# Attention block on one core: values of two head pairs in one stretch every second round

**Trace summary.** The page is one execution under the profiler, slowest core; times in us unless marked ns, Lnnn a source line. Parts: engine busy times, 40 slices in busy tenths (PEclk is TensorE's granted clock), DMA queues, the critical chain, the costliest instruction groups (busy, mean ns, idle before and its releaser), DMA issues.

```text
span 1146.2 us, 32975 instructions
## 1 busy us (share of the span) xinstructions
PE 1136.6 (99%) x9553; PEld 934.8 (82%) x9553; DVE 902.8 (79%) x3537; ACT 1021.5 (89%) x3076; POOL 858.4 (75%) x1691
## 2 busy tenths in 40 slices
PE   8999999999999999999999999999999999999998
PEld 7788887888888888888888888888888888877887
DVE  8877777777778778777777777777777787887996
ACT  7988898888989898898989888988889898988997
POOL 6997978878787878787887878788787878784220
PEclk9999999999999999999999999999999999999999
DMA  6100000000000000000000000000000000000112
GB/s 189 57 2 3 2 0 0 0 0 0 0 0 0 0 0 0 0 0 0 0 0 0 0 0 0 0 0 0 0 0 0 0 0 0 1 2 9 39 44 57
DMA packets 13122, 11.58 MB, mean 10 GB/s; under 512 B 672, under 2 KB 10400, under 8 KB 13088
## 3 DMA queue, kind: packets, MB, share of 16 engines
q1 hardware_dynamic: 13088, 11.16, 3.2%
HBM read 6.96 MB, written 4.19 MB: 10 GB/s over the span
## 4 chain that ended last, share of the span: by engine, by line
PE 96%; ACT 2%; DVE 1%; issue 0%; DVEq 0%
PE bank L669 18%; PE bank L636 18%; PE bank L214 15%; PE bank L650 14%; PE bank L215 13%; PE bank L216 13%; PE bank L646 1%; ACT work L888 1%; PE bank L601 1%; PE bank L677 1%; PE bank L566 1%; PE bank L701 1%; PE bank L783 0%; DVE work L1125 0%; ACT k_hi L879 0%
## 5 line engine op out<-in xcount | busy, mean ns | idle before, releaser
L888 ACT ACTIVATE work<-work,row_min 128x192 f32<-128x192 f32 (+1 forms) x1024 | 482.3, 473 | 103.2 <-DVE row_min L1125 102.5
L410 POOL TENSOR_SCALAR work<-work,inv_sum 128x256 f32<-128x256 f32 (+2 forms) x1024 | 439.1, 443 | 156.8 <-DVE inv_sum L1134 155.1
L1125 DVE CUSTOM_DVE_ANT_0 work<-bank,mask 128x192 f32<-128x192 f32 (+1 forms) x512 | 169.5, 387 | 122.8 <-PE bank L636 121.2
L669 PE MATMUL bank<-work,v 128*64 128x256 f32 (+1 forms) x2048 | 222.0, 359 | 0.0
L650 PE MATMUL bank<-ident,work 128*128 128x128 f32 x1536 | 202.5, 272 | 0.0
L888 ACT ACTIVATION_READ_ACCUMULATOR work<-work,row_min 128x1 f32 x1024 | 193.9, 189 | 0.0
L650 PEld LDWEIGHTS bank<-ident,work 128*128 128x128 f32 x1536 | 178.9, 140 | 15.1
L669 PEld LDWEIGHTS bank<-work,v 128*64 128x64 f32 x2048 | 135.6, 136 | 59.9 <-issue 0.4
L420 POOL TENSOR_TENSOR o_lo<-o_f,o_hi 128x512 fp32r<-128x512 f32 x128 | 165.7, 1295 | 10.7
L1125 DVE CUSTOM_DVE_ANT_0 work<-bank,mask_turned 128x192 f32<-128x192 f32 (+1 forms) x512 | 168.6, 385 | 0.0
L636 PE MATMUL bank<-k_hi,q_hi 64*128 64x192 f32 (+1 forms) x1024 | 158.8, 305 | 2.2 <-ACT work L918 1.0
(11 more groups left out here) (151 smaller groups left out, 2429.8 us busy)
## 6 DMA issues: line engine op xcount, KB each, us to landing
out<-x_all SPq DMA_DIRECT2D x15, 256.0 KB, 2.3
x_all<-in_wgt SPq DMA_DIRECT2D x2, 448.0 KB, 4.7
x_all<-in_wgt SPq DMA_DIRECT2D x2, 256.0 KB, 4.4
late_raw<-in_wot SPq DMA_DIRECT2D x1, 512.0 KB, 6.6
late_raw<-in_fw SPq DMA_DIRECT2D x2, 256.0 KB, 7.1
x_all<-in_x SPq DMA_DIRECT2D x2, 128.0 KB, 2.2
x_all<-in_x SPq DMA_DIRECT2D x1, 256.0 KB, 6.1
out<-x_all SPq DMA_DIRECT2D x2, 128.0 KB, 1.9
```

The costliest lines, as they stand in the source:

```text
L410: last = pool.tensor_scalar(a, a, scale, 1.0, ALU.mult, ALU.mult)
L669: last = pe.matmul(dst, v[:, 2 * b + j, head:head + HEAD_DIM], src, start=j == 0, stop=j == 1)
L888: last = act.activation(a, a, ACT.Exp, bias=row_min[:, s % 4, n:n + 1], scale=-1.0, accum_out=row_sum[:, s % 4, n:n + 1])
L1125: last = dve.tensor_tensor_reduce(out=probs[:, s % 4, PROBS_OFF[hd][i]:PROBS_OFF[hd][i] + KEYS[i]], in0=s_ps[s % 2][hd][:, M_OFF[i]:M_OFF[ ...
```

**Timings so far.**

| | before |
|---|---|
| median of three runs | 1148.1 us |
| profiled execution, its own time | 1148.06 us |
| its span | 1146.2 us |
| PE (TensorE matmul) busy | 1136.6 us, 99% |
| PEld (weight load) busy | 934.8 us, 82% |
| ACT (ScalarE) busy | 1021.5 us, 89% |
| DVE (VectorE) busy | 902.8 us, 79% |
| POOL (GpSimd) busy | 858.4 us, 75% |
| granted TensorE clock | 1.00 |
| chain that ended last | PE 96%, ACT 2%, DVE 1% |

**Computes.**

```python
def attn(x, W1, b1, W2, b2, Wg, bg, Wo, bo):
    h = silu(x @ W1.T + b1) @ W2.T + b2
    q, k, v = split(h @ Wg.T + bg, 3)             # 16 heads of 64 each
    dots = einsum('bhid,bhjd->bhij', q, k) * 64 ** -0.5
    dots = where(j >= i + 64, -inf, dots)         # j: key, i: query
    attn = softmax(dots)
    out = einsum('bhij,bhjd->bhid', attn, v)
    return out @ Wo.T + bo

def ffn(x, w1, b1, w2, b2):
    return gelu(x @ w1 + b1) @ w2 + b2            # the exact GELU

x = x + attn(layernorm(x), ...)
x = x + ffn(layernorm(x), ...)
```

**Modification.** Every round keeps its scores, its k and q projections, its transposes and one output projection. Values are made only in odd rounds: those of pair `u - 3` into a ring bank, and right behind them those of pair `u - 2` into `pv_ps`. The transposed probabilities get two buffers, one for even and one for odd pairs. The output projection is four pairs back instead of three, and the split outputs have four slots instead of two. Tasks are spread anew so that even rounds have two and odd rounds one, and the k and q projections swap ring banks from round to round. ScalarE, VectorE and GpSimd follow this order: in odd rounds ScalarE copies out two values results and moves one pair of exponentials ahead of k and q; the copies of the transposed probabilities stand behind k and q in every round. In the first group the low parts of late weights and the first v projections are made elsewhere, and behind the last group one output projection more is made. In the feed-forward part one residual moves ahead of one low part in the last step but one.

```diff
+T_COLS = 7 * P
...
-        work = sb("work", [P, 12 * 512])
+        work = sb("work", [P, 8 * T_COLS])
...
-        probs = work[:, 0:8 * 512].rearrange("p (r c) -> p r c", r=4)
-        probs_t = work[:, 8 * 512:12 * 512].rearrange("p (h c) -> p h c", h=2)
+        probs = work[:, 0:4 * T_COLS].rearrange("p (r c) -> p r c", r=4)
+        probs_t = work[:, 4 * T_COLS:].rearrange("p (n h c) -> p n h c", n=2, h=2)
...
-        FIRST_V_PS = (pv_ps, o_ps)
+        FIRST_V_PS = (pv_ps,)
...
-        TASKS = {0: (("v", 0, 2), ("v", 0, 3)), 1: (("v", 0, 4), None), 2: (("v", 0, 5), ("tx", 1, 0)),
-                 3: (("v", 0, 6), ("m1", 1, 0)), 4: (("v", 0, 7), None), 5: (("ty", -1, 0), None),
-                 6: (("m2", 1, 0), None), 7: (("v", 1, 0), ("v", 1, 1))}
+        TASKS = {0: (("v", 0, 1), ("v", 0, 2)), 1: (("v", 0, 3), None), 2: (("v", 0, 4), ("tx", 1, 0)),
+                 3: (("v", 0, 5), None), 4: (("v", 0, 6), ("m1", 1, 0)), 5: (("ty", -1, 0), None),
+                 6: (("v", 0, 7), ("m2", 1, 0)), 7: (("v", 1, 0), None)}
 
         def home(kind, i):
 
-            return 1 if kind in ("q", "tx", "m1", "ty") or (kind == "v" and i in (1, 3)) else 0
+            return 0 if (kind, i) in (("v", 1), ("v", 4), ("v", 6), ("v", 7)) or kind == "kq"[1 - i % 2] else 1
...
-        MOMENTS_AT, NORMAL_AT, SILU_AT, PARTS_AT, SWAP_AT, Y_AT = 0, 1, 4, 5, 7, 3
+        MOMENTS_AT, NORMAL_AT, SILU_AT, PARTS_AT, SWAP_AT, Y_AT = 0, 1, 5, 6, 7, 4
...
-                pool.tensor_scalar(o_hi[:, p % 2, :], o_f32[:, :], 1.0, 1.0, ALU.mult,
+                pool.tensor_scalar(o_hi[:, p % HCHUNKS, :], o_f32[:, :], 1.0, 1.0, ALU.mult,
                                    ALU.mult).then_inc(o_hi_ready, 1)
                 pool.wait_ge(o_hi_ready, pair + 1)
-                pool.tensor_tensor(o_lo[:, p % 2, :], o_f32[:, :], o_hi[:, p % 2, :].bitcast(F32),
+                pool.tensor_tensor(o_lo[:, p % HCHUNKS, :], o_f32[:, :], o_hi[:, p % HCHUNKS, :].bitcast(F32),
                                    ALU.subtract).then_inc(o_ready, 1)
...
+                if u % 2 == 0 and not (first and u < 4):
+                    values_parts(n - 3, (u - 3) % PAIRS)
                 normalise(n * 2, 2 * u)
-                if first and u == 1:
-                    pool.wait_ge(wof_in, 48)
-                    hi_part(w_hi[:, W_O:W_F1], late_raw[:, 0:W_F1 - W_O], wo_hi_ready)
                 if u == MOMENTS_AT and not first:
                     inverse_deviations(it + 1, mv_ready, rstd_step, rstd_ready)
                 if u in F_MOMENTS_AT and last:
                     inverse_deviations(F_MOMENTS_AT.index(u), f_mv, f_rstd_step, f_rstd)
-                if not (first and u < 2):
-                    values_parts(n - 2, (u - 2) % PAIRS)
+                if u % 2 and not (first and u == 1):
+                    values_parts(n - 3, (u - 3) % PAIRS)
                 normalise(n * 2 + 1, 2 * u + 1)
...
+            values_parts(GROUPS * PAIRS - 3, PAIRS - 3)
...
+                elif kind == "values":
+                    pe.wait_ge(o_f32_ready, it * PAIRS + i + 1)
...
-                                     (o_hi[:, p % 2, :], o_lo[:, p % 2, :]), first=p == 0, last=p == PAIRS - 1)
+                                     (o_hi[:, p % HCHUNKS, :], o_lo[:, p % HCHUNKS, :]), first=p == 0, last=p == PAIRS - 1)
...
-            def values(it, p, first):
+            def values(it, p, first, ps=pv_ps, passed=0):
 
                 pair = it * PAIRS + p
                 for hd in range(2):
@@ -658,14 +681,14 @@
                 pe.wait_ge(v_ready, it * 8 + p // 4 * 4 + 4 - V_FIRST)
                 if first and p == 0:
                     pe.wait_ge(v_first, V_FIRST)
-                if not (first and p == 0):
-                    pe.wait_ge(o_f32_ready, pair)
+                if ps is pv_ps and not (first and p == 1):
+                    pe.wait_ge(o_f32_ready, pair - passed)
                 for b in range(2):
                     for j in range(2):
                         for hd in (j, 1 - j):
                             head = (2 * p + hd) * HEAD_DIM
                             to = slice(b * SEQ + PV_TO[b][j][0], b * SEQ + PV_TO[b][j][1])
-                            dst, src = pv_ps[hd * HEAD_DIM:(hd + 1) * HEAD_DIM, to], probs_t[:, hd, slice(*PT_KEYS[b][j])]
+                            dst, src = ps[hd * HEAD_DIM:(hd + 1) * HEAD_DIM, to], probs_t[:, p % 2, hd, slice(*PT_KEYS[b][j])]
                             last = pe.matmul(dst, v[:, 2 * b + j, head:head + HEAD_DIM], src,
                                              start=j == 0, stop=j == 1)
...
                 for b in range(2):
                     scores(it, u, b, first)
-                if not (first and u < 2):
-                    values(*pair_before(it, u, 2), first and u == 2)
+                if u % 2 and not (first and u == 1):
+                    group_of, p = pair_before(it, u, 3)
+                    free(held[0])
+                    held[0] = ("values", group_of, p)
+                    values(group_of, p, first, ring[0])
+                    values(*pair_before(it, u, 2), first, pv_ps, 1)
                 if last and u == PAIRS - 1:
+                    free(held[0])
                     f_transpose_x(1)
                 before, p = pair_before(it, u, 1)
                 if first and u in (0, 1):
                     pe.wait_ge(wqk_ready, u + 1)
-                if first and u in (3, 4):
-                    pe.wait_ge(wqk_late, u - 2)
+                if first and u == 3:
+                    pe.wait_ge(wqk_mid, 1)
+                if first and u == 4:
+                    pe.wait_ge(wqk_late, 1)
                 if not (last and u == PAIRS - 1):
                     run(("k", *pair_after(it, u)))
                     run(("q", *pair_after(it, u)))
@@ -760,20 +790,20 @@
                         transposes(before, 2 * p + b, True)
                 if first and u == 0:
                     pe.wait_ge(wv_ready, 1)
-                    for i in range(2):
+                    for i in range(V_FIRST):
                         do(("v", it, i), FIRST_V_PS[i])
-                if first and u == 1:
+                if first and u == 2:
                     pe.wait_ge(wv_ready, 2)
-                if first and u in (3, 7):
-                    pe.wait_ge(wo_ready, (u + 1) // 4)
-                if not (first and u < 3):
-                    out_projection(*pair_before(it, u, 3), first)
+                if first and u in (4, 7):
+                    pe.wait_ge(wo_ready, 1 if u == 4 else 2)
+                if not (first and u < 4):
+                    out_projection(*pair_before(it, u, 4), first)
                 for task in tasks(it, u, first, last):
                     if task:
...
-                held = [("k", it, 0), ("q", it, 0)] if first else [("v", it, 0), ("v", it, 1)]
+                held = [("k", it, 0), ("q", it, 0)] if first else [("q", it, 0), ("v", it, 0)]
...
+            out_projection(end, PAIRS - 4, False)
...
-            def values_out(pair, p, first):
+                act.copy(probs_t[:, p % 2, 0, slice(*PT_COPIED[b])], s_ps[b][0][:, slice(*T_SPAN[b])]).then_inc(pt_ready[0], 1)
+
+            def values_out(pair, p, first, ps=pv_ps):
                 act.wait_ge(pv_done, pair + 1)
                 if not (first and p == 0):
                     act.wait_ge(o_ready, pair)
-                identity(o_f32[:, :], pv_ps[:, :], B_QKV + 2 * PAIRS + p).then_inc(o_f32_ready, 1)
+                identity(o_f32[:, :], ps[:, :], B_QKV + 2 * PAIRS + p).then_inc(o_f32_ready, 1)
...
-                if not (first and u < 2):
-                    values_out(n - 2, (u - 2) % PAIRS, first and u == 2)
+                if u % 2 and not (first and u == 1):
+                    values_out(n - 3, (u - 3) % PAIRS, first, ring[0])
+                    exponentials(n * 2 + 1, 2 * u + 1, (0,))
                 if not (last and u == PAIRS - 1 or first and u < 2):
                     evacuate(("k", *pair_after(it, u)))
                     evacuate(("q", *pair_after(it, u)))
                 if last and u == PAIRS - 1:
                     f_xnt_out(1, 1)
-                exponentials(n * 2 + 1, 2 * u + 1, (0,))
                 if not (first and u < 2):
-                    probs_t_out(n * 2 - 2, 0)
-                exponentials(n * 2 + 1, 2 * u + 1, (1,))
-                if not (first and u < 2):
-                    probs_t_out(n * 2 - 1, 1)
+                    for b in range(2):
+                        probs_t_out(n * 2 - 2 + b, b, u - 1)
+                exponentials(n * 2 + 1, 2 * u + 1, (1,) if u % 2 and not (first and u == 1) else (0, 1))
+                if u % 2 and not (first and u == 1):
+                    values_out(n - 2, (u - 2) % PAIRS, first)
                 task = tasks(it, u, first, last)[0]
...
             def unit(it, u, first, last):
                 n = it * PAIRS + u
+                odd_task = None if u % 2 else tasks_before(it, u, first, last)[0]
```

(74 more changed lines are left out.)

**Predicted.** The prediction took TensorE, busy throughout the middle window, to bound the kernel. From 1148.1 us it took 12.6 us for joined values and added 2 us for leftover waits: about 1137.5 us, range 1130 to 1148 us.

**Outcome.** The edit cost 1.8% of the run time.

The changed kernel takes 1169.28 us (median, 1165.99 to 1169.65 over four runs) against 1148.22 us (four runs): slower by 21.1 us, ratio 1.0179 with a 95% interval of 1.0166 to 1.0191. The span of its profiled execution is 1167.3 us, also 21.1 us more. Three of the four runs took 1169.11 to 1169.65 us at a mean granted clock of 0.997, one took 1165.99 us at 1.000.

What follows compares the result with a forecast made beforehand.

Steps and rivals of the forecast that it cites:

- 2 us for leftover waits: Uneven rounds: moved evacuations and the second probabilities buffer should absorb most waiting; 2 us was added to the time.
- nothing for the reordered start and end: First and last groups: their changed order of work was charged with no time at all.
- TensorE set the time: Middle of the run: TensorE busy for all 200 us from 450 to 650 us, ScalarE for 179.43 us.
- The gain of joined values: Two pairs' values in one stretch every second round: 0.20 us net each, 12.6 us for 63 double stretches.
- The second stretch: Second pair's values in a double stretch: should add 1.39 us, its sixteen loads, instead of 1.66 + 0.10 us.
- the new edge: Scores to projections in rounds without values: charged 0.17 us, the idle time from wide matmuls to scores.
- The other side: Short rounds: scores or transposes wait 0.4 us for ScalarE or VectorE, 64 times, 25 us; near 1160 us, slower 0.13.
- the 0.22 us: Scores bank: ScalarE's copy of transposed probabilities ends at 500.72 us, overwriting scores start at 500.94 us; 0.22 us to spare.

**Why the prediction of a gain was wrong.**

The kernel with the change took 1169.28 us instead of the 1137.5 us forecast (1130 to 1148), and against 1148.22 us before. The step that failed is the one that took off 2 us for leftover waits and "nothing for the reordered start and end". In the steady part the waits and restarts of the short rounds, those without values, cost 1.6 us in each group of eight rounds, some 22 us in the 14 middle groups, and the start and the end got 3.5 and 4.2 us longer.

- **What bounds the kernel.** The forecast let TensorE set the time. That was right for the kernel before: no wait of TensorE is listed in its 14 middle groups. It did not stay right once every second round lost a values stretch of 1.66 us.
- **The gain of joined values.** Forecast 12.6 us, from 0.20 us for each of 63 double stretches. The traces show 0.64 us a group, about 10 us in 16 groups: a double stretch takes 3.18 us where two took 3.33. The direction was right, the size about a quarter too high, and two of its terms missed in opposite ways. The second stretch costs 1.52 us, not the 1.39 us of its weight loads. And scores followed by a projection take 1.58 us, just as scores followed by values, so the new edge, charged with 0.17 us against 0.10 us saved, costs no more than the old one. The Trainium skill, page "TensorEngine Tiling (Array Packing)", section "Key Properties", says that a change of tiling mode drains TensorE; the 0.28 us without a weight load behind values agree, and the change takes one such edge away in two rounds.
- **The main cause: in the first round of a group VectorE's work outlasts TensorE's.** In round 0 VectorE begins the low part of k 5.35 us after the first score, before and after the change, because row maxima, the wait for ScalarE's exponentials and 1.25 us of layer norm statistics stand ahead of it. The v task, a projection of a block of v, needs k's bank. TensorE used to come to it after 6.87 us; without values in that round it could start it after 5.30 us and starts it after 6.13 us. These 0.83 us are half of the 1.6 us a group that short rounds lose, where joining gains 0.64 us. With three quarters of the statistics left out in 14 groups the kernel took 1157.76 us: 11.5 of the 21.1 us are gone, 10.7 of them in the 14 middle groups, and groups take 63.9 us instead of 64.7. With the statistics only moved behind the low parts it took 1169.74 us: VectorE's copy of the probabilities then came later and held the next scores.
- **The other short rounds.** They wait 0.1 us for the row maxima, and the low part of k frees its bank 5.23 us after the first score, where the next task starts at 5.30 us. There it is ScalarE that VectorE follows: it copies k out from 3.78 to 4.45 us, and VectorE's low part of k begins at 4.48 us. With the output projection made ahead of the transposes, the statistics moved and the first normalisation moved back, the kernel took 1167.09 us and round 2 still 6.62 us. Transposes and tasks together cost 0.8 us a group, which by itself is more than joining brings: with most of the statistics gone, groups were still 0.1 to 0.2 us longer than before the change.
- **The start.** It was charged with nothing. The span up to group 1 grew by 3.5 us, and one placement in it cost 5 us: with the first normalisation of x back in round 1 the kernel took 1164.23 us. In round 2 it ran beside GpSimd's weight preparation, took 3.66 instead of 1.32 us and made TensorE stand for 2.23 us. TensorE then ran at a mean granted clock of 0.59 for 7.8 us. At the granted clock of 1.00 those 7.8 us would have held the same work in 4.6 us, so by this estimate about 3.2 of the 5 us are clock. The one of four runs whose mean clock was 1.000 instead of 0.997 was 3.1 to 3.7 us shorter, which agrees.
- **The end.** From the last group on, the run got 4.2 us longer. Three rounds wait for the low part of k, by 0.7, 1.4 and 0.7 us more than a plain projection takes (1.47, 2.14 and 1.47 against 0.78 us), where statistics or a normalisation stand ahead of it, and one output projection waits 1.42 us for GpSimd's low part of the values. This was read from the trace and not tried alone.
- **The other side.** The forecast named it: short rounds whose scores or transposes wait 0.4 us for ScalarE or VectorE, 64 times, with an end near 1160 us and a chance of 0.13. In kind that is what came, and the mean loss of a short round was 0.4 us. But the waits are not even, 0.83 us in round 0 and some 0.2 us in the others, the main one stood at the bank of k instead of at the scores, and the start and end came on top. The forecast had looked at the 0.22 us between ScalarE's copy out of a scores bank and the next scores. The number that told was 0.8 us, from the end of the low part of k to the task in round 0, where 1.66 us were to be taken out.

What stays open is how much of this the rest of the change forces. With one pair's values in every round again, and the other parts of the change kept, the kernel took 1186.18 us (values alternating between two banks) and 1181.80 us (one bank). The waits of short rounds were gone in both, but others came: for ScalarE's copy of values out of the bank of q, and for VectorE's copies of the probabilities. So the time isn't explained by joining alone; it is the new length of even rounds together with an order of work on ScalarE and VectorE that did not suit it. A kernel with full statistics in a long round was not tried.

**What to carry to other kernels.**

A saturated engine with almost no waits doesn't show the slack of the others. Before a stage is moved out of a round, measure for each buffer that the round reuses the time from the round's start to its release by the other engines, and compare it with the new time at which the saturated engine comes: here 6.1 us against 5.3 us. Such a comparison points at side tasks of another engine (here 1.25 us of statistics in round 0), which might move to the rounds that became longer; that was not tried here. Reordering inside the round only moved the wait. Weigh such a change in pairs of rounds: 0.16 us gained in each pair is lost by 0.2 us of wait in one.

**What was not expected of the hardware.**

VectorE's normalisation of x, four instructions of 128x128, took 3.66 us instead of 1.32 us. One of them lasted 1.43 us, from 32.51 to 33.94 us, and ended just when GpSimd's 1.03 us instruction from 32.91 to 33.94 us did; the next lasted 1.43 us from 33.94 us, over GpSimd's 1.27 us instruction that began at 34.03 us. The Trainium skill, page "SBUF — State Buffer", section "SBUF: two separate sides", says that VectorE, in an operation that uses both of its ports, and GpSimd share a port pair that goes to whichever starts first, for its whole instruction. The first coinciding end fits that; the second pair does not fit by its recorded starts, as VectorE's instruction began 0.09 us ahead of GpSimd's and was long all the same. Whether VectorE used both of its ports no row tells. Not every GpSimd instruction had this effect: with the normalisation back in round 1 it ran beside GpSimd's normalising of the probabilities, from 28.36 us on, and took its 1.32 us.

A standstill of 2.23 us, at the end of 9.2 us in which TensorE was busy for 5.58 us, was followed by 7.8 us at a mean granted clock of 0.59. In the kernel that lacks this wait the clock is 1.00 in the windows around. The wait gave the occasion for it and not the certainty: with values apart in two banks TensorE waited 2.2 us at the same place and kept a clock of 1.00, and one of four runs of the changed kernel had a mean clock of 1.000. Where it came, the lower clock cost more (3.2 us, an estimate from the 0.59) than the wait itself.
